# A mixture of 4096 experts in fp32: from three dense tiles and one gathered tile to two and two

**Trace summary.** One profiled execution on the slowest core, in us unless ns is written; L12 is line 12 of the kernel. 1 busy time (PEld: TensorE's weight loads), 2 busy tenths in 40 slices (PEclk: granted clock), 3 DMA queues, 4 the chain that ended last, 5 costly groups with the idle time before them and its releaser, 6 DMA issues.

```text
span 447.3 us, 8563 instructions; the slowest of 8 cores (437.5 to 447.3 us)
## 1 busy us (share of the span) xinstructions
PE 389.0 (87%) x2173; PEld 345.1 (77%) x2173; DVE 355.3 (79%) x840; ACT 228.4 (51%) x573; POOL 245.7 (55%) x244
## 2 busy tenths in 40 slices
PE   5798739879898979899869999799999996989887
PEld 5798639879888857667757889799999994767765
DVE  2699946998476989999874589848756598899995
ACT  2333327557646555656622313567776655565561
POOL 3827996486855679889521100001415155989872
PEclk9899959989998999999989999989999999999999
DMA  7407554576444435455360122715544432434542
GB/s 187 135 1 202 177 151 132 134 221 215 126 155 124 130 117 153 147 166 189 132 228 8 48 96 73 249 58 188 194 153 144 151 114 96 128 123 138 171 148 95
DMA packets 30065, 62.59 MB, mean 140 GB/s; under 512 B 9707, under 2 KB 10347, under 8 KB 30016
## 3 DMA queue, kind: packets, MB, share of 16 engines
q1 hardware_dynamic: 20512, 54.05, 37.8%
q0 software_dynamic: 9504, 7.98, 6.7%
HBM read 79.21 MB, written 9.44 MB: 198 GB/s over the span
## 4 chain that ended last, share of the span: by engine, by line
PE 39%; DVE 17%; issue 15%; DMA 12%; ACT 8%; POOL 7%; DVEq 0%; ACTq 0%; SPq 0%; POOLq 0%
PE B L988 22%; PE O L1036 8%; DMA rows<-experts,idx 6%; PE O L988 5%; DMA raw<-weights 4%; DVE w L866 4%; DVE rows L820 3%; DVE B L836 3%; ACT w L505 3%; POOL hs L392 3%; ACT hot L543 3%; DMA hid<-query_weights 2%; POOL w L385 2%; DVE gated L802 1%; PE O L1100 1%
## 5 line engine op out<-in xcount | busy, mean ns | idle before, releaser
L988 PE MATMUL O<-w,hs 128*128 128x512 f32 x576 | 138.8, 395 | 16.7 <-POOL hs L392 9.3
L988 PEld LDWEIGHTS O<-w,hs 128*128 128x128 f32 x576 | 105.6, 188 | 48.6 <-issue 27.4
L988 PE MATMUL B<-xT,w 128*128 128x384 f32 x768 | 141.2, 340 | 0.0
L988 PEld LDWEIGHTS B<-xT,w 128*128 128x128 f32 x768 | 133.9, 190 | 0.1
L406 POOL DMA_INDIRECT rows<-experts,idx x64 | 79.3, 1239 | 60.2 <-DVE share L766 37.2
L505 ACT CAST w<-raw 128x512 fp32r<-128x512 f32 x128 | 78.3, 616 | 26.2 <-DMA raw<-weights 17.9
L385 POOL TENSOR_TENSOR w<-raw,w 128x512 fp32r<-128x512 f32 x36 | 49.2, 1378 | 49.8 <-ACT w L505 49.4
L1036 PE MATMUL O<-hot 128*128 128x128 f32 x384 | 53.8, 300 | 22.9 <-ACT hot L543 19.1
L1036 PEld LDWEIGHTS O<-hot 128*128 128x128 f32 x384 | 51.0, 212 | 26.8 <-issue 26.8
L392 POOL TENSOR_TENSOR hs<-hid,hs 128x384 fp32r<-128x384 f32 x56 | 59.7, 1069 | 14.2 <-ACT hs L582 13.0
L866 DVE TENSOR_TENSOR w<-raw,w 128x512 fp32r<-128x512 f32 x60 | 60.6, 1011 | 2.5 <-ACT w L505 2.5
(11 more groups left out here) (99 smaller groups left out, 407.4 us busy)
## 6 DMA issues: line engine op xcount, KB each, us to landing
raw<-weights SPq DMA_DIRECT2D x64, 512.0 KB
lows<-w SPq DMA_DIRECT2D x16, 512.0 KB, 5.2
w<-lows SPq DMA_DIRECT2D x16, 512.0 KB, 5.3
xres<-x SPq DMA_DIRECT2D x4, 256.0 KB, 5.6
hid<-query_weights SPq DMA_DIRECT2D x2, 512.0 KB, 7.8
rows<-last_expert POOLq DMA_DIRECT2D x2, 512.0 KB
rows<-experts,idx POOLq DMA_INDIRECT x64
y<-xres SPq DMA_DIRECT2D x4, 256.0 KB, 2.1
```

The source lines that it names most:

```text
L988: ins = pe.matmul(out, lhs(a), rhs(b), start=first and k == 0, stop=last and k == 2)
```

**Timings so far.**

| | value |
|---|---|
| median of 3 runs | 445.6 us |
| span of the profiled execution (slowest core, 2) | 447.3 us |
| spans of the 8 cores in it | 437.5 to 447.3 us |
| TensorE matmul busy | 389.0 us (87%) |
| VectorE busy | 355.3 us (79%) |
| GpSimd busy | 245.7 us (55%) |
| ScalarE busy | 228.4 us (51%) |
| DMA | 62.59 MB, mean 140 GB/s |
| chain that ended last | PE 39%, DVE 17%, issue 15%, DMA 12%, ACT 8%, POOL 7% |
| mean granted TensorE clock, core 2 | 0.969 |

**Computes.**

```python
def ffn(x):  # 4 heads, top 8, 4096 experts of 512, 128 keys
    q1, q2 = split(x @ Wq)        # per head 64 + 64
    s1, i1 = top_k(q1 @ keys[:, :, 0], 8)
    s2, i2 = top_k(q2 @ keys[:, :, 1], 8)
    final_scores, pk = top_k(s1[..., :, None] + s2[..., None, :], 8)   # of the 64 sums
    final_indices = (i1 * 128 + i2)[pk]      # above 4095: the last expert
    hidden = silu(einsum('btd,bthkd->bthk', x, e_down[final_indices]))
    hidden = hidden * relu(final_scores)
    return einsum('bthk,bthkd->btd', hidden, e_up[final_indices])

x = x + 0.5 * ffn(layernorm(x))
z = layernorm(x)
x = x + (butterfly(z @ W_b_rank @ W_b_state) @ W_c_rank @ W_c_model + D_vec * z)
x = x + 0.5 * ffn(layernorm(x))
```

**Change tried.** Each stage now has two gathered tiles (places 0 and 1; 66 picks) and two dense ones (places 2 and 3). Which tiles these are is listed in `TILES`. All products are plain fp32: the split of weights, activations, queries and hidden values is gone, with the stored low parts (`lows`) and their DMAs; weights are loaded straight into seven buffers. A down step is a duo of two expert blocks with 256 columns to a product. Gates take 8 batches a stage. The second gathered tile is transposed, multiplied by the query weights, scored and searched inside the down projection (`LATE_AT`), and merged after it. Part of the picks is scaled by ScalarE and added by GpSimd (`pool_adds`), the rest is added by VectorE into PSUM. One of `gated1`'s multiplications moves from VectorE to GpSimd (`values`). Of the branch, tile 0 runs in the up projection of the first stage, tiles 2 and 3 between the stages, tile 1 in the down projection of the second.

```diff
+TILES = [(0, 1, 2, 3), (2, 1, 0, 3)]
+ND = 2
+DT = ND * P
+SEARCH = (0, 2, 3, 1)
...
+DUOS = STEPS // 2
+NWP = 7
+NROW = 10
+NTMP = 6
...
+GATES_AT = [[4, 5, 6, 7, 9, 11, 13, 15], [4, 5, 6, 7, 9, 11, 13, 15]]
+DVE_GATES_FROM = 14
+GROUPS = [[0, 0, 1, 2, 3, 4, 4, 4], [0, 0, 1, 2, 3, 4, 4, 4]]
+DOWN_PICKS = [sum(g) for g in GROUPS]
+LAG = 2
+LEFT = 8
...
+def pool_adds(s, k):
+    if k < DOWN_PICKS[s]:
+        return k % ADDED_IN_DOWN != 0
+    return k % ADDED_IN_UP == 0 and k < 52
...
         hid = sb("hid", [P, STEPS, DT])
-        w = sb("w", [P, NW, 2, D], F32R)
-        raw = sb("raw", [P, NR, 2, D])
-        hs = sb("hs", [P, NH, 2, DT], F32R)
-        xT = sb("xT", [P, 2, KC, TOK], F32R)
-        wq = sb("wq", [P, 2, 2, KC, PAIR], F32R)
-        keys = sb("keys", [P, 2, HEADS, 2 * NK], F32R)
+        w = sb("w", [P, NWP, 2, D])
+        rows = sb("rows", [P, NROW, 2 * D])
+        xT = sb("xT", [P, KC, TOK])
...
+            def row_add(n):
+                s, k = divmod(n, ALL_PICKS)
+                if not pool_adds(s, k):
+                    return
+                t = TILES[s][k // PICKS]
+                pool.wait_ge(scaled, rows_scaled(n))
+                if rows_scaled(n) > 1:
+                    pool.wait_ge(added_pool, rows_scaled(n) - 1)
+                pool.tensor_tensor(xres[:, t, :], xres[:, t, :], rows[:, n % NROW, D:2 * D], ALU.add).then_inc(added_pool, 1)
             def gather(s, k):
...
+                g, j = divmod(k, PICKS)
+                if j == 0:
                     pool.dma_start(slot, last_d).then_inc(gathered[n % NROW], 16)
                     return
-                pool.wait_ge(merge_c, merged(s, 0, MERGE))
-                pool.indirect_dma_start(slot, None, experts_d, bass.IndirectOffsetOnAxis(ap=idx[:, k - 1:k], axis=0),
+                if j == 1:
+                    pool.wait_ge(merge_c, merged(s, g))
+                pool.indirect_dma_start(slot, None, experts_d, bass.IndirectOffsetOnAxis(ap=idx[:, g, j - 1:j], axis=0),
...
+            def values(s, m):
+                n = s * BATCHES + m
+                d, b = divmod(m, NB)
+                if b == 0:
+                    pool.wait_ge(eq_done, s * ND + d + 1)
+                if n >= 2:
+                    pool.wait_ge(placed, n - 1)
+                groups = slice(b * GB, b * GB + GB)
+                pool.tensor_tensor(gated1[:, n % 2, :, :], eq[:, d, groups, :],
+                                   pick[:, d, 2, groups].unsqueeze(2).to_broadcast([P, GB, STEPS]), ALU.mult).then_inc(value_done, 1)
             def gate(s, i):
...
+                for k in range(NROW):
+                    fetch(s, k)
+                if s == 0:
+                    for lvl in range(3):
+                        butterfly(lvl)
+                values(s, 0)
+                values(s, 1)
+                if s == 0:
+                    for lvl in range(3, LEVELS):
+                        butterfly(lvl)
+                for n in range(1, BATCHES):
+                    for k in group(s, n - 2):
+                        fetch(s, k + NROW)
+                    if n + 1 < BATCHES:
+                        values(s, n + 1)
+                    if s and n == 3:
+                        rstd(1, "ffn", 1)
+                    for i in range(cut(s, 0), cut(s, 1)):
+                        if n == next(m for m in range(NB, BATCHES) if GATES_AT[s][m] > i):
+                            gate(s, i)
+                for k in group(s, BATCHES - 2):
+                    fetch(s, k + NROW)
+                for i in range(cut(s, 1), DVE_GATES_FROM):
+                    gate(s, i)
+                for k in range(sum(GROUPS[s][:BATCHES - 1]) + NROW, ALL_PICKS):
+                    fetch(s, k)
+                    if s == 0 and k == PICKS + LAG + NROW - 3:
+                        rstd(1, "pre", 0)
+                    if s == 0 and k == PICKS + LAG + NROW + 1:
+                        rstd(1, "ffn", 0)
+                    if s == 0 and k == ALL_PICKS - LEFT - LAG + NROW - 1:
+                        rstd(1, "pre", 2)
+                        rstd(1, "pre", 3)
...
+                if pool_adds(s, k):
+                    act.wait_ge(weighted, n + 1)
+                    row = rows[:, n % NROW, D:2 * D]
+                    act.activation(row, row, ACT.Copy, scale=hval[:, 2, k:k + 1]).then_inc(scaled, 1)
...
+                dve.scalar_tensor_tensor(out=products[:, n % 2, :], in0=rows[:, n % NROW, 0:D], scalar=1.0, in1=K[:, X_BANK[g], :],
+                                         op0=ALU.mult, op1=ALU.mult, accum_out=hval[:, 0, k:k + 1]).then_inc(projected, 1)
...
+                row, total = rows[:, n % NROW, D:2 * D], K[:, SUM_BANK[g], :]
                 dve.wait_ge(weighted, n + 1)
-                up_row = rows[:, n % NROW, D:2 * D]
-                if k == 0:
-                    dve.tensor_scalar(acc[:], up_row, hval[:, 2, k:k + 1], None, ALU.mult).then_inc(added, 1)
+                if k == first_of_dve(s, g):
+                    dve.tensor_scalar(total, row, hval[:, 2, k:k + 1], None, ALU.mult).then_inc(added_dve, 1)
                 else:
...
+                    if n % NB == 0:
+                        blocks_hot(s, n // NB)
+                    hots(s, n)
+                    if n == 0:
+                        search(s, 3)
+                    elif n == 1:
+                        merge_all(s, 3, 0, 5)
+                    elif n == 2:
+                        merge_all(s, 3, 5)
+                    elif n == 7:
+                        search(s, 1)
+                    if s:
+                        if n == 3:
+                            branch_sum(1)
+                            statistics(1, "ffn", 1)
+                        elif n == 4:
+                            normalise(1, "ffn", 1)
                     if n:
-                        gates_mult(s, *divmod(n - 1, NB))
-                    if n > EARLY:
-                        add(s, n - EARLY - 1)
-                    if n >= EARLY:
-                        project(s, n - EARLY)
-                gates_mult(s, ND - 1, NB - 1)
-                for i in range(DVE_GATES[0], AHEAD_AT - 1):
+                        gates_mult(s, n - 1)
+                    for k in group(s, n - 1):
+                        add(s, k)
+                    for k in group(s, n):
+                        project(s, k)
+                gates_mult(s, BATCHES - 1)
+                for i in range(DVE_GATES_FROM, DUOS):
                     gate(s, i)
+                for k in range(DOWN_PICKS[s] - GROUPS[s][BATCHES - 1], DOWN_PICKS[s] - LAG):
+                    add(s, k)
+                merge_all(s, 1)
+                for k in range(DOWN_PICKS[s], ALL_PICKS + LAG - (LEFT + LAG if s == 0 else 0)):
+                    step(s, k)
+                    if s == 0:
+                        if k == PICKS + LAG - 1:
+                            take_gathered(0, 0)
+                            statistics(1, "pre", 0)
+                        elif k == PICKS + LAG:
+                            normalise(1, "pre", 0)
+                        elif k == PICKS + LAG + 3:
+                            branch_sum(0)
+                            statistics(1, "ffn", 0)
+                        elif k == PICKS + LAG + 4:
+                            normalise(1, "ffn", 0)
+                    elif k == PICKS + LAG - 1:
+                        take_gathered(1, 2)
                 if s + 1 == STAGES:
                     break
+                left = ALL_PICKS - LEFT
+                take_dense(0, 2)
+                statistics(1, "pre", 2)
+                take_dense(0, 3)
+                statistics(1, "pre", 3)
+                normalise(1, "pre", 2)
+                normalise(1, "pre", 3)
+                for k in range(left, left + 4):
+                    step(0, k)
+                branch_sum(2)
+                statistics(1, "ffn", 2)
+                branch_sum(3)
+                statistics(1, "ffn", 3)
+                normalise(1, "ffn", 2)
+                normalise(1, "ffn", 3)
+                for k in range(left + 4, ALL_PICKS + LAG):
+                    step(0, k)
+                take_gathered(0, 1)
                 statistics(1, "pre", 1)
+                search(1, 0)
+                merge_all(1, 0)
                 normalise(1, "pre", 1)
+                search(1, 2)
+                merge_all(1, 2)
...
-            def three(out, lhs, rhs, first, last):
-                for k, (a, b) in enumerate(((H, H), (H, L), (L, H))):
-                    ins = pe.matmul(out, lhs(a), rhs(b), start=first and k == 0, stop=last and k == 2)
-                return ins
...
+                duo_w = weights_at(s * STEPS + i)
+                if i >= 2:
+                    pe.wait_ge(silu_done, s * DUOS + i - 1)
+                for b in range(2):
+                    for c in range(KC):
+                        ins = pe.matmul(down_out(i)[:, b, :], duo_w[:, b, c * P:c * P + P], xT[:, c, DT:], start=c == 0, stop=c == KC - 1)
```

(153 more changed lines are left out.)

924 lines of the change are left out of this document (297 added, 627 removed).

**Estimate beforehand.** TensorE was taken to bound the kernel before (389.0 us of matmuls in 447.3). Adding each stage by its later engine gave 33 + 90 + 70 + 43 + 90 + 83 = 409, with friction 412 us; 8 in 10 between 394 and 436.

**Outcome.** The kernel now needs 2.5% more time.

The changed kernel took 457.7 us (median of 5 runs, 455.9 to 458.4), the kernel before 454.3 us (5 runs, 444.8 to 458.1); the ratio of the fast executions alone (left out are those in which one die ran over 1% longer than the other, or the time was over 1.5% above the fastest) is 1.0253 (95% interval 1.0213 to 1.0292), so it is 2.5% slower. The profiled execution has a span of 454.9 us on core 7, for 447.3 before. What a core takes goes with its granted TensorE clock. In each of the five executions of the changed kernel six cores had a mean clock of 0.837 to 0.853 and took 447.4 to 456.8 us; the other two had 0.881 to 0.905 and took 438.0 to 446.2. In the profile the difference is in the first down projection: from 78 to 133 us core 7 was granted 0.81, and cores 4 and 5, the two of the second kind, 0.94.

The account below looks back on a forecast made before the run.

Parts of the forecast that it names:

- the sum of phases: Whole kernel: 33 + 90 + 70 + 43 + 90 + 83 = 409 us, with a little friction 412 us.
- the waits, on both engines: Down projections: about 3 us of TensorE waits in each; up projections: VectorE's picks at some 1.45 us, no wait term.
- The start, 33 us: From the kernel's start until the first down projection: 33 us.
- Each down projection 90 us, with about 3 us of waits: Each down projection on TensorE: 61 us products, 18 gates, 8 late search, about 3 waits; 90 us.
- The price of a plain fp32 record: Dense matmuls on TensorE: an fp32 record estimated at 0.24 us for 256 columns and 0.455 for 512.
- TensorE's sum: TensorE, whole kernel: dense 240 us for 280, gates 36 for 54, queries and scores about 9 more; some 340 us.
- The prediction's way to 460 us: Strongest opposite case: dearer fp32 records add 20 us in down projections, gather and late-search gaps 28: 412 + 20 + 28 = 460.
- VectorE's sum: VectorE, whole kernel: loses 60.6 us of weight splits, has 66 picks more, 26 additions go to GpSimd; stays near 345 us.
- The pick itself: Up projections on VectorE: 40 or 48 picks at some 1.45 us each.
- 70 and 83: Up projections, VectorE later than TensorE's 58 us: about 70 us in the first stage, 83 in the second with its end.
- Between the stages: TensorE waits for normalisation, branch and search: 30 us apart before, 43 us taken with picks in between.

**Why the prediction was wrong.**

The main cause: most of what the change took away lay off the path of its phase, and the waits on the path stayed. In the up projections the picks of a stage (66 in all, most of them here), which pass one by one through GpSimd's gathers and VectorE, end last, and TensorE idles for 21 us after the first and 33 us after the second. With half of the up projection's matmuls left out the second up projection still took 88 us, as with all of them, and the kernel, mostly without the low clock, 445.9 us, as the kernel before; with a quarter of the picks left out and all matmuls kept it took 407.5 us. In the down projections TensorE ends last, and stood waiting for gates much as before: VectorE's 31 us less work in the first bought 4 us at most (113.9 to 110.2). That it became 2.5% slower rather than equal goes with the clock: in the five executions, cores with a mean granted clock of 0.837 to 0.853 took 447.4 to 456.8 us, the others (0.881 to 0.905) 438.0 to 446.2. What makes the clock fall is open. It seems not to be the kernel alone: with seven picks more in the down projection and the same work, on another chip, one execution of ten had it; the changed kernel itself was not run there, and again on its own chip seven of eight had it.

Predicted were 412 us, 394 to 436; the sum of phases gave 409 us, the profile 454.9. The steps that failed are the waits, on both engines: about 3 us of them were taken for each down projection, where TensorE waited 13.8 and 14.5 us, and none for VectorE in the up projections, where it waited 21 and 14 us. They are 22 and 24 us too little. The low clock added about 9 us of TensorE's time in the first down projection, which had no term; a shorter stretch between the stages gave 7 back and cheaper products in the second down projection 2. Together these are the 46 us between 409 and 454.9. Phase by phase:

- The start, 33 us, was right (32.5).
- "Each down projection 90 us, with about 3 us of waits" missed by 20 and 9 us. In the profile TensorE was busy for 96.4 and 84.9 us of them, for 87 predicted; the 9 us more in the first are the clock. The rest are waits. On a core without the low clock the first down projection took 101.7 us, of which TensorE worked 81 and waited 20.7, 14.1 of them before the first batch of gates. A wait like this stood in the kernel before; timelines of PE, the kernel before, core 2, and the changed kernel, core 7:

```profile
63.03 3.75 PE L1036 MATMUL O<-hot 128*128 128x128 f32 x16 [10.23 <-ACT hot L543]
```

```profile
58.47 3.75 PE L953 MATMUL K<-hot 128*128 128x128 f32 x16 [9.02 <-ACT hot L510]
```

  The first gates begin 27.1 us after the first down product before, 26.0 us after it now, and at 57.0 to 58.5 us on all 16 cores of two profiles of the changed kernel, whatever their clock: shorter products ahead of them only lengthened the wait (9.0 us on core 7 at 0.81, 14.1 us at full clock). What holds them back stands in GpSimd's queue. Timeline of POOL, changed kernel, core 7:

```profile
35.91 1.06 POOL L365 DMA_INDIRECT rows<-experts,idx  x1 [5.69 <-DVE share L703]
...
46.43 1.99 POOL L365 DMA_INDIRECT rows<-experts,idx  x1 [0.27 <-issue]
48.46 1.48 POOL L386 TENSOR_SCALAR fw<-fw,fac 64x32 f32<-64x32 f32 x4
...
52.56 2.52 POOL L386 TENSOR_SCALAR fw<-fw,fac 64x32 f32<-64x32 f32 x4 [0.17 <-POOL fw L389]
...
55.88 1.18 POOL L400 TENSOR_TENSOR gated<-eq,pick 128x256 f32<-128x256 f32 x2
```

  The gates' first multiplication was moved to GpSimd behind nine indirect gathers and three levels of the butterfly, 20 us in all. No experiment undid this order, so what it costs is read from the trace and not shown.
- The price of a plain fp32 record was set too high, not too low: at full clock 0.216 us for 256 columns (32 records in a row took 7.07 us and 16 took 3.62, so 3.45/16) and 55.17/128 = 0.431 for 512, for 0.24 and 0.455 in the prediction. TensorE's sum was predicted as 340 us; it was 336.6 on a core without the low clock and 359.8 in the profile, where a record of 256 columns took 0.255 in the mean. The prediction's way to 460 us counted on dearer records, 0.28 us and 0.56, and on gaps of 14 us in each stage. The gaps are there. At full clock such records are not; at 0.81, which it did not foresee, one of 256 columns came near them, (8.58 - 4.38)/16 = 0.26 us. That its 460 lies by the 457.7 measured is in part luck.
- VectorE's sum was predicted near 345 us and was 304.5. The pick itself was taken at 1.45 us and came at 1.27. Both errors were on the safe side, and still the up projections took longer, 88.3 and 88.4 us for 70 and 83. The time that VectorE needs was taken as its work in a row, and its waits and its order were left out: it was busy for 67.2 and 74.6 us and waited for the rest. In the first stage it waited 8.6 us for the branch's product, which stands late in TensorE's order, 5.2 before it took the sum of the first gathered tile (in the second stage the same wait, 5.5 us, is for GpSimd's additions), 3.7 for gathered rows and 3.0 for silu.
- Two operations of VectorE at the start of the up projections took 4.93 and 5.94 us, for 0.41 and 0.69 elsewhere. Timeline of the changed kernel, core 7, each beside GpSimd's gates:

```profile
143.83 4.93 DVE L667 TENSOR_TENSOR s<-v 128x256 f32<-128x256 f32 x1
...
143.54 4.94 POOL L408 TENSOR_TENSOR hid<-hid,tmp 128x512 f32<-128x512 f32 x4
...
366.38 5.94 DVE L790 TENSOR_TENSOR hid<-hid,tmp 128x512 f32<-128x512 f32 x1 [3.52 <-ACT tmp L539]
...
366.84 4.93 POOL L408 TENSOR_TENSOR hid<-hid,tmp 128x512 f32<-128x512 f32 x4
```

  All read two operands from SBUF, and VectorE's end 0.3 and 0.6 us after GpSimd's four. The Trainium skill, page "SBUF — State Buffer", section "SBUF: two separate sides", says that the pair of ports that the two engines share is an exclusive lock, for an operation of VectorE with two SBUF inputs too, and that whichever starts first has it for the whole instruction while the other blocks. The trace agrees that VectorE's operation is held, for 4.5 and 5.3 us, until all four of GpSimd's have ended. On the order it doesn't: by the profile, whose times on GpSimd are rough, the second one began 0.46 us before GpSimd's four and was held all the same. No run kept the two engines apart here, so the lock as the cause isn't tested.
- Between the stages 36 us were needed for 43 predicted.
- The clock has no term in the prediction. The mean over the span was 0.969 before and 0.844 in the profile, 0.81 from 78 to 133 us, where TensorE was busy for 53.6 of 55 us. The Trainium skill, page "TensorE: Matmul & The Clock Gate", section "Seeing it yourself", tells of a limiter that takes a whole die to 13/16 once three of its cores run dense matmuls. 0.81 is that figure, and in the profile all four cores of one die had it. But of one die, in one execution, cores 0 and 1 were granted 0.94 from 78 to 131 us and cores 2 and 3 0.81, with the same work, so the die did not go as a whole. With dense weights of zero three executions of five still had cores at a mean of 0.79 to 0.85, where the Trainium skill has all-zero operands untouched (the search's operands were not zero here). In both the measurement decides.

**What to carry to other kernels.**

Add up a change by phase, and ask in each phase which engine ends last after the change: time taken from the other engine there is worth nothing, however large it is in the sum over the span. Give each phase its waits too, and read them from the kernel before: TensorE's 18 us in the first down projection stood in its trace. A chain that passes item by item through two engines of equal pace (here 1.27 us a pick on VectorE and on GpSimd) needs both shortened. When work is moved to an engine with a queue in program order, look at what stands ahead of it there, and at who waits behind.

**What the runs showed of the hardware.**

- The granted clock can stay at 0.81, between the levels of 1.2 and 2.4 GHz (0.5 and 1), for 53 us of nearly unbroken matmuls, for two cores of a die while the other two are granted 0.94; records of 256 columns took 4.38/16 = 0.274 us for 3.62/16 = 0.226 in groups of 16.
- After TensorE's waits of 9 to 14 us ahead of the first batch of gates the granted clock was 0.50, the lower level of 1.2 GHz, and the first group of 16 gate records took 3.75 us, for 1.95 at full clock. This comes on top of the wait.
- Indirect gathers in a row are issued one every 1.26 to 1.29 us (mostly 0.99 busy and 0.27 to 0.30 ahead), and an addition on GpSimd costs 1.28 us and 0.5 us more ahead of the next gather.
